# Counts of a sort moved under the first gathers, two heads per product, and one-hots on ScalarE, in a four-layer graph network

## The chip, the cores and the metric

The kernel runs on one core of a Trainium2 chip. The metric is the device time of one execution in microseconds (us), the median of several runs. Inputs and outputs lie in device memory; the whole network is one program.

## The reference, cut to what matters

There are 6250 nodes with 64 features and 200000 edges, each with a `src` and a `dst`; the edges come sorted by `dst`. Four graph layers follow one another, each in a residual layer norm:

```python
# L0, mean over neighbours
sums = segment_sum(xs[src], dst); out0 = sums / max(counts, 1)
# L1, attention with 4 heads; here i = src, j = dst of an edge
xh = (x @ lin_w.T).reshape(n, h, d)
ealpha = exp(leaky_relu(a_dst[i] + a_src[j], 0.2))
attn = ealpha / (segment_sum(ealpha, i)[i] + 1e-9)
out1 = segment_sum(attn[:, :, None] * xh[j], i).reshape(n, h * d) @ out_w.T + out_b
out1 = layernorm(elu(out1) + x)
# L2, edge convolution with a batch norm over edges; L3, typed gates and a softmax over edges
x = layernorm(x + out_k)          # after each of the four
```

L0, L2 and L3 sum by `dst`, the order that the edges come in. L1 sums by `src`, so the kernel sorts the edges by `src` itself.

## The kernel before, in words

Nodes stand in 49 windows of 128 (`OW` is 50, one more for padding). Edges stand in columns of 128; a window and its edges make pairs, padded to 1616 pair columns, which are worked on in 202 batches of 8 (two batches are a turn). `KP` is 1664 columns in 13 groups.

Each layer has a long gather phase: `mean` (L0), `attention` (L1), `edge_a` (L2), `gate_a` (L3). GpSimd (POOL in the profile) issues one indirect DMA for each of the 1616 pair columns (`gather_rows`, L291): it fetches 128 rows of a table by `idx_now`. DVE writes the eight indices of batch b + 2 when the rows of batch b have landed (`put_indices`, L312). DVE makes a one-hot `OH` of 128 x 128 for each column, and TensorE multiplies the one-hot with the gathered rows and so adds them up by node. The rings have two slots.

The phases that the change touches, in order:

- `order`: the edges' `src` and `dst` are loaded and turned into columns. DVE then makes, for each of 50 windows, a mask `order_IN` of 128 x 1664 (L646), and TensorE counts it with 13 one-column products (L606). DVE works out packed payloads (L652 to L663), copies the counts (L666), waits for four products with triangular and block matrices (L616), and makes from them the run lists `pick` (L676 to L686) and the table `jump` (L688 to L691). SP stores `pick` to `lists` (L583) and waits for it before the phase ends.
- `mean`: 202 batches in three stages, under each of which DVE does a piece of the sort. 25 turns of `ranks`: two windows a turn are masked (L840), scanned (L850) and merged (L853, a predicated copy). One turn that turns the ranks over. 52 turns of `spreads`, four 8-column pieces of the permutation each: DVE makes for each piece the one-hot of the low part `OHL` (128 x 1024, through L826), of the high part `OHH` (L860) and the values `MV` (L865), TensorE moves the payload with them (L933), and ACT copies finished blocks out (L752, L756). Then 23 turns of `rest` with the gathers alone. In `ranks` and `rest` DVE reads the row of numbers for `OH` from PSUM (`iotaPS` in bank 7), in `spreads` from SBUF (`iotaF`), since bank 7 is in use. ACT narrows `OH` to bf16 (L741), SP stores it.
- `norm1`, `merge`, `by_src`, `node1`: short phases that end the sort and make the table for `attention`.
- `attention`: for each batch DVE makes `AL` (L1376, L1377), ACT takes its exponential into `MSG` (L1326), DVE makes the transposed one-hot `OHT` (L1360), weighs the rows in four quarters (`weigh`, L1354) with adds of the batch before between them (`take_sums`, L1342), and makes the next batch's `OH` in two halves (L1346). TensorE spreads (L1415) and sums (L1431). The gather of batch b + 2 may be issued when the fourth `weigh` of batch b is done.
- `node2`: the 4 heads of each node are multiplied by a combined matrix `C1`, in 7 groups of 7 windows. Per group TensorE turns 28 blocks of 128 x 64 (L1531), ACT copies each head's 896 columns out of PSUM (L1464), TensorE multiplies 28 times with 64 rows (L1538), DVE adds a bias (L1492).

Nothing orders the engines but semaphores and the order in which each one's instructions are written.

## Time and profile before

| | us |
|---|---|
| median of 3 runs | 10580.41 |
| lowest, highest | 10576.5, 10591.1 |
| the profiled execution's own time | 10583.94 |
| its span in the trace | 10582.1 |

The profiled execution is 3.5 us over the median, 1.8 us of it outside the span. The page's first part gives each engine's busy time, its second the same in 40 slices of 265 us. The gather phases are read best with groups of instructions over one stretch, the short phases with instructions in order of time.

### The profile page before, as it was taken

Reading aid. Unit: us, or ns where it says so; the run is one execution under the profiler, and the core shown is the slowest. Engines: PE = TensorE matmul, PEld = TensorE weight load, DVE = VectorE, ACT = ScalarE, POOL = GpSimd, SP = SyncE. Lnnn points to the kernel's source line nnn. Section 1 sums busy time; section 2 is a strip of 40 time slices with the busy share of each in tenths; the row PEclk is TensorE's granted clock in tenths of the full one; section 3 lists DMA queues with packets and bytes.
Section 4 is the critical chain, followed back from the end, with each engine's and each line's share of the span. In section 5 each row is a group of like instructions: output and inputs, shape, how many; then the busy total and the mean of one; then the engine's idle time right before and its main releaser. Section 6 shows DMA issues by size and latency. Waiting matters only on the chain. (4 is left out here: it accounts for less than half of the span.)

```text
span 10582.1 us, 191436 instructions
## 1 busy us (share of the span) xinstructions
PE 6653.1 (63%) x56824; PEld 5640.3 (53%) x56825; DVE 6170.1 (58%) x9674; ACT 1326.1 (13%) x2258; POOL 6560.8 (62%) x6528
## 2 busy tenths in 40 slices
PE   4334444432588888888666666666677777777565
PEld 3334444432455555555555555555556666666465
DVE  4666666514566767676411111113878888888786
ACT  0221011110000000000100000002760000000053
POOL 0777777775377777777077777774007777777400
PEclk5555555555677777777555555555558888888755
DMA  1111111121122222222033323324753333333375
GB/s 30 46 46 46 45 46 45 47 52 36 41 50 50 51 49 50 49 51 45 15 77 78 77 78 77 77 77 126 241 166 104 104 104 104 104 104 104 100 242 153
DMA packets 567614, 842.88 MB, mean 80 GB/s; under 512 B 166602, under 2 KB 229100, under 8 KB 567560
## 3 DMA queue, kind: packets, MB, share of 16 engines
q1 hardware_dynamic: 332632, 514.90, 15.2%
q0 software_dynamic: 234928, 327.28, 14.3%
q8 instruction: 32, 0.52, 0.0%
q14 instruction: 22, 0.18, 0.0%
HBM read 652.22 MB, written 189.42 MB: 80 GB/s over the span
## 5 line engine op out<-in xcount | busy, mean ns | idle before, releaser
L291 POOL DMA_INDIRECT gate_a_G<-gate_table,idx_now x1616 | 1533.0, 949 | 1118.5 <-DVE idx_now L312 599.6
L291 POOL DMA_INDIRECT mean_G<-x_pad,idx_now x1616 | 1758.1, 1088 | 674.1 <-issue 509.7
L291 POOL DMA_INDIRECT attention_G<-att_table,idx_now x1616 | 1669.1, 1033 | 591.9 <-issue 502.0
L291 POOL DMA_INDIRECT edge_a_G<-edge_table,idx_now x1616 | 1536.8, 951 | 769.2 <-issue 470.1
L344 PE MATMUL PS<-mean_G,mean_OH 128*128 128x65 f32 x3232 | 741.6, 421 | 1127.3 <-DMA mean_G<-x_pad,idx_now 1125.6
L1431 PE MATMUL PS<-attention_MSG,attention_OH 128*128 128x260 f32 x3232 | 1219.7, 554 | 366.0 <-DVE parts L1342 365.9
L2110 PEld LDWEIGHTS PS<-parts,gate_a_OHT 128*128 128x128 bf16 x19392 | 1346.1, 112 | 109.0 <-issue 109.0
L312 DVE COPY idx_now<-src_idx 128x8 uint32 (+1 forms) x408 | 72.0, 177 | 2282.2 <-DMA edge_a_G<-edge_table,idx_now 1281.6
L2110 PE MATMUL PS<-parts,gate_a_OHT 128*128 x19392 | 1380.7, 244 | 0.0
L344 PEld LDWEIGHTS PS<-mean_G,mean_OH 128*128 128x128 f32 x3232 | 704.5, 330 | 1177.8 <-issue 1177.8
L1431 PEld LDWEIGHTS PS<-attention_MSG,attention_OH 128*128 128x128 f32 x3232 | 870.0, 284 | 650.4 <-DVE parts L1342 471.7
L1729 PE MATMUL PS<-parts,edge_a_OHT 128*128 x4848 | 582.6, 234 | 779.1 <-DVE edge_a_OHT L1686 778.7
L2053 DVE TENSOR_SCALAR gate_a_OHT<-PS,iotaT 128x1024 bf16<-128x1024 f32 x812 | 985.1, 1275 | 3.7 <-PE PS L2089 3.7
L1729 PEld LDWEIGHTS PS<-parts,edge_a_OHT 128*128 128x128 bf16 x4848 | 461.8, 108 | 884.5 <-issue 788.2
L1342 DVE TENSOR_TENSOR parts<-parts,PS 128x260 f32 x1616 | 674.5, 417 | 205.6 <-PE PS L1431 195.5
L1415 PE MATMUL PS<-parts,attention_OHT 128*128 x4872 | 587.8, 174 | 53.3 <-DVE attention_OHT L1360 51.6
L1354 DVE TENSOR_TENSOR attention_MSG<-attention_G,attention_MSG 128x512 f32<-128x512 f32 x808 | 554.6, 687 | 68.6 <-issue 68.1
L1740 PE MATMUL PS<-valid,edge_a_HS 128*64 (+1 forms) x3232 | 572.9, 246 | 5.1 <-ACT edge_a_SQ L1670 5.1
L1415 PEld LDWEIGHTS PS<-parts,attention_OHT 128*128 128x128 bf16 x4872 | 434.0, 96 | 252.0 <-issue 88.5
L1740 PE MATMUL PS<-valid,edge_a_SQ 128*64 (+1 forms) x3232 | 568.3, 245 | 0.0
L1740 PEld LDWEIGHTS PS<-valid,edge_a_HS 128*64 128x64 f32 x3232 | 530.3, 224 | 17.8 <-ACT edge_a_SQ L1670 5.1
L1740 PEld LDWEIGHTS PS<-valid,edge_a_SQ 128*64 128x64 f32 x3232 | 539.3, 227 | 0.0
(455 smaller groups left out, 8381.6 us busy)
## 6 DMA issues: line engine op xcount, KB each, us to landing
held<-gate_a_HS SPq DMA_DIRECT2D x202, 260.0 KB, 2.3
gate_b_HS<-held SPq DMA_DIRECT2D x202, 260.0 KB, 3.3
attention_KEYS<-key_flat SPq DMA_DIRECT2D x203, 256.0 KB
one_hots<-mean_OHB SPq DMA_DIRECT2D x202, 256.0 KB, 2.1
edge_a_KEYS<-key_flat SPq DMA_DIRECT2D x202, 256.0 KB, 3.9
held<-edge_a_HS SPq DMA_DIRECT2D x202, 256.0 KB, 2.1
edge_b_HS<-held SPq DMA_DIRECT2D x202, 256.0 KB, 3.4
edge_b_OH<-one_hots SPq DMA_DIRECT2D x202, 256.0 KB, 3.3
```

Of the source, the lines that this page charges most:

```text
L291: pool.indirect_dma_start(out=ring(s, u), out_offset=None, in_=table, in_offset=bass.IndirectOffsetOnAxis(ap=idx_now[:, s, u:u + 1], axis= ...
L312: nc.vector.tensor_copy(idx_now[:, s, :], idx[:, bass.ds(b * B, B)]).then_inc(idx_ready, 1)
L344: return nc.tensor.matmul(PS[:, bass.ds(a, width)], OH[:, s, u, :], rows, start=False, stop=True, skip_group_check=True)
L1342: nc.vector.tensor_tensor(to, to, bank(sums_bank[u])[:, 0:HA], ALU.add).then_inc(added, 1)
L1354: return nc.vector.tensor_tensor(MSG[:, s, us, 0:H * D].rearrange("p b (h d) -> p b h d", d=D), G[:, s, us, 0:D].unsqueeze(2).to_broadcast ...
L1415: ins = nc.tensor.matmul(bank(s)[:, u * H:(u + 1) * H], OHT[:, s, u, :], part1_at(at[u], c), start=(c == 0), stop=(c == 2))
L1431: nc.tensor.matmul(bank(sums_bank[u])[:, 0:HA], OH[:, s, u, :], MSG[:, s, u, :], start=True, stop=True).then_inc(agg_done, 1)
L1729: ins = nc.tensor.matmul(bank(s)[:, u * D:(u + 1) * D], OHT[:, s, u, :], part2_at(at[u], c), start=(c == 0), stop=(c == 2))
L1740: ins = nc.tensor.matmul(bank(4)[0:D, c:c + 1], t[:, s, u, :], one, start=False, stop=True, skip_group_check=True)
L2053: ins = nc.vector.tensor_scalar(OHT[:, s, r, :], codesPS, iotaT[:, r:r + 1], None, ALU.is_equal)
L2110: ins = nc.tensor.matmul(to.rearrange("p (k d) -> p k d", d=D), OHT[:, s, r, u * P:(u + 1) * P], mine[:, 0:r + 2:r + 1, :], start=(c == 0 ...
```

## The change

- `order` keeps the loading, the transposes and the payloads. The 50 masks, the counts, the four products, the run lists and the store of `lists` go into `mean`.
- `mean` gets a first stage of 13 turns (26 batches): in each batch DVE makes `OH` and two window masks, TensorE adds the batch and then counts two windows in bank 7. After 6 turns the first counts are copied out, after 13 the second, the four products follow one by one through bank 7, and DVE makes lists and `jump`; then `ranks` begin. SP stores `lists` between two stores of one-hots. `rest` shrinks from 23 turns to 10. The new stage reads `iotaF` from SBUF.
- In `spreads` every second `OHL` is made by ACT: eight activations `Abs(key - i)` of 128 x 128 into `AWAY`, then one `Relu(1 - AWAY)` of 128 x 1024. The low part is kept in f32 for that.
- In `attention` ACT makes `OH` in the same way; DVE's two halves are gone.
- In `node2` two heads are turned, copied and multiplied together: 14 transposes of 128 x 128, 2 copies and 14 products of 128 rows a group.

```diff
@@ mean, DVE
+                    def count(w, i):
+                        ring_free(dve, counted, w)
+                        nc.vector.tensor_scalar(IN[:, i, :], win16c, iotaF[:, bass.ds(w, 1)], None,
+                                                ALU.is_equal).then_inc(in_window, 1)
+
+                    def counts(t):
+                        for s in range(2):
+                            gathered(t * 2 + s, s, t)
+                            for i in range(2):
+                                count(t * 4 + (2 * s + i), i)
...
+                    with dve.Fori(SPLIT, COUNTS) as t:
+                        counts(t)
...
+                    dve.wait_ge(counted, 4 * COUNTS)
+                    nc.vector.tensor_copy(cnt16[:, CUT:OW, :], bank(7)[:, 0:(OW - CUT) * GROUPS]
+                                          .rearrange("p (w g) -> p w g", g=GROUPS)).then_inc(cnt_ready, 1)
+                    for r in range(4):
+                        to = (base, total)[r // 2].rearrange("p w g -> p (w g)")
+                        dve.wait_ge(totalled, r + 1)
+                        nc.vector.tensor_copy(to[:, r % 2 * HALF:(r % 2 + 1) * HALF],
+                                              bank(7)[:, 0:HALF]).then_inc(tot_taken, 1)
...
@@ mean, DVE, spread
-                        hot(OHL, s, b, iotaF[:, :], lo16).then_inc(low, 1)
+                        if s == 0:
+                            hot(OHL, s, b, iotaF[:, :], lo32).then_inc(low, 1)
@@ mean, ACT
+                    def low_hot(k):
+                        b = k * 2 + 1
+                        if not (isinstance(k, int) and k == 0):
+                            act.wait_ge(low_act, k)
+                            act.wait_ge(placed, b - 1)
+                        for u in range(B):
+                            ins = nc.scalar.activation(AWAY[:, u, :], iotaF[:, :], ACT.Abs,
+                                                       bias=lo32[:, bass.ds(b * B + u, 1)], scale=-1.0)
+                        ins.then_inc(away, 1)
+                        act.wait_ge(away, k + 1)
+                        nc.scalar.activation(OHL[:, 1], AWAY[:, :, :], ACT.Relu, bias=1.0,
+                                             scale=-1.0).then_inc(low_act, 1)
@@ mean, PE
+                    def tallies(t, first):
+                        for s in range(2):
+                            add(t * 2 + s, s, t)
+                            for i in range(2):
+                                tally(t * 4 + (2 * s + i), i, first)
...
@@ attention, ACT
+                    def one_hot(b, s):
+                        if not (isinstance(b, int) and b == 0):
+                            act.wait_ge(oh_ready, b)
+                        for u in range(B):
+                            ins = nc.scalar.activation(AWAY[:, u, :], iotaF[:, :], ACT.Abs,
+                                                       bias=by_src_key[:, bass.ds(b * B + u, 1)], scale=-1.0)
+                        ins.then_inc(away, 1)
+                        act.wait_ge(away, b + 1)
+                        if not (isinstance(b, int) and b < 2):
+                            act.wait_ge(agg_done, (b - 1) * B)
+                        nc.scalar.activation(OH[:, s], AWAY[:, :, :], ACT.Relu, bias=1.0, scale=-1.0).then_inc(oh_ready, 1)
...
                             nc.scalar.activation(MSG[:, s, :, H * D:HA], AL[:, s, :, :],
                                                  ACT.Exp).then_inc(exp_ready, 1)
+                            one_hot(b + 1, 1 - s)
@@ node2, PE
-                        for h in range(H):
-                            if h == 3:
-                                hold(pe, "tensor", xt_ready, g * H + 1)
+                        for h in range(H // 2):
                             for j in range(WG):
-                                at = (h % 3) * 2 * BANK + j * P
-                                ins = nc.tensor.transpose(PS[0:D, at:at + P], stage[:, j, h, :], ident[:, :])
+                                at = h * 2 * BANK + j * P
+                                ins = nc.tensor.transpose(
+                                    PS[:, at:at + P], stage[:, j, 2 * h:2 * h + 2, :].rearrange("p h d -> p (h d)"), ident[:, :])
...
                         for j in range(WG):
-                            for h in range(H):
+                            for h in range(H // 2):
                                 ins = nc.tensor.matmul(bank(6)[:, j * D:(j + 1) * D], XT[:, h, j * P:(j + 1) * P],
-                                                       C1[:, h, :], start=(h == 0), stop=(h == H - 1))
+                                                       C1[:, h, :], start=(h == 0), stop=(h == H // 2 - 1))
```

How the instructions stand, first on DVE at the end of `order` and the start of `mean`, before the change:

```order
L686 COPY order_pick<-order_upto 128x650
L688 COPY parts<-order_base 128x650
L689 TENSOR_TENSOR parts<-parts,order_base 128x50x12
L691 TENSOR_TENSOR parts<-parts,order_cnt 128x50x12
L573 UNCONDITIONAL_BRANCH
L815 UNCONDITIONAL_BRANCH
L312 COPY idx_now<-src_idx 128x8 x2
L819 MEMSET mean_G 128x16
L820 MEMSET PS 128x4096
L822 COPY PS<-iotaF 128x128
L840 TENSOR_SCALAR parts<-parts,iotaF 128x1664
L826 TENSOR_TENSOR mean_OH<-PS,key 128x1024
```

The same place in the changed kernel (L621 and L623 are the last of the payloads, L842 makes the window masks):

```order
L621 TENSOR_SCALAR parts<-parts 128x1664
L623 CAST parts<-parts 128x1664
L567 UNCONDITIONAL_BRANCH
L787 UNCONDITIONAL_BRANCH
L312 COPY idx_now<-src_idx 128x8 x2
L791 MEMSET mean_G 128x16
L792 MEMSET PS 128x4096
L795 TENSOR_TENSOR mean_OH<-iotaF,key 128x1024
L312 COPY idx_now<-src_idx 128x8
L842 TENSOR_SCALAR parts<-parts,iotaF 128x1664 x2
```

The first indices now stand right behind the payloads; the masks stand behind the first batch's indices. What DVE does between the last mask and the first rank, in the changed kernel (L862 and L867 wait for TensorE, L888 restores the numbers in bank 7):

```order
L862 CAST parts<-PS 128x338
L867 COPY parts<-PS 128x325 x4
L870 COPY parts<-parts 128x650
L871 SCALAR_TENSOR_TENSOR parts<-parts 128x650
L874 TENSOR_TENSOR parts<-parts 128x650
L875 TENSOR_TENSOR parts<-parts 128x650
L877 TENSOR_TENSOR parts<-parts,lists_blk 128x650
L879 COPY mean_pick<-parts 128x650
L882 COPY parts<-parts 128x650
L888 COPY PS<-iotaF 128x128
L809 TENSOR_SCALAR parts<-parts,iotaF 128x1664
```

This chain now stands ahead of the one-hot and the indices of the batches that follow. On ACT in the first turn of `attention`, before the change:

```order
L1221 UNCONDITIONAL_BRANCH
L1320 UNCONDITIONAL_BRANCH
L1326 ACT_TABLE_LOAD
L1326 ACTIVATE attention_MSG<-attention_AL 128x8x4 x2
L109 UNCONDITIONAL_BRANCH
```

Before, the exponentials of the first two batches follow each other. The same turn in the changed kernel (L1377 is `Abs`, L1383 `Relu`, L1390 the exponential):

```order
L1377 ACTIVATE attention_AWAY<-iotaF,parts 128x128 x8
L1383 ACTIVATE attention_OH<-attention_AWAY 128x1024
L1390 ACT_TABLE_LOAD
L1390 ACTIVATE attention_MSG<-attention_AL 128x8x4
L1377 ACTIVATE attention_AWAY<-iotaF,parts 128x128 x8
L1383 ACTIVATE attention_OH<-attention_AWAY 128x1024
L1390 ACTIVATE attention_MSG<-attention_AL 128x8x4
```

Nine activations now stand between one exponential and the next, with one table load ahead of them all.

## Rows read from the trace of the kernel before

**Rows 1.** The page: span, and busy time of each engine.

```profile
span 10582.1 us, 191436 instructions
PE 6653.1 (63%) x56824; PEld 5640.3 (53%) x56825; DVE 6170.1 (58%) x9674; ACT 1326.1 (13%) x2258; POOL 6560.8 (62%) x6528
```

**Rows 2.** Instructions in time order, `order`: start, duration (us), engine, line, operation [idle before].

```profile
99.60 0.17 DVE L623 MEMSET order_edge<- 2x128 uint32 x1 [0.58 <-PEq L477]
...
120.43 1.22 DVE L646 TENSOR_SCALAR order_IN<-order_win16c,iotaF 128x1664 bf16<-128x1664 bf16 x2
...
222.77 1.02 DVE L652 TENSOR_SCALAR parts<-parts 128x1664 int32<-128x1664 int32 x1
...
234.04 0.83 DVE L666 CAST order_cnt<-PS 128x650 bf16<-128x650 f32 x1
...
246.48 0.78 DVE L691 TENSOR_TENSOR parts<-parts,order_cnt 128x600 f32<-128x600 f32 x1
...
254.54 0.24 DVE L312 COPY idx_now<-src_idx 128x8 uint32<-128x8 uint32 x2 [7.28 <-PEq L218]
```

**Rows 3.** POOL's gathers by stretch (busy, mean ns, idle): 255:835, 860:2070, 2080:2530, 2820:5005, 5258:7312.

```profile
L291 POOL DMA_INDIRECT mean_G<-x_pad,idx_now x408 | 449.7, 1102 | 285.5 <-DVE idx_now L312 155.8 <-issue 123.9 <-PE PS L344 5.8
...
L291 POOL DMA_INDIRECT mean_G<-x_pad,idx_now x826 | 945.4, 1145 | 267.2 <-issue 267.2
...
L291 POOL DMA_INDIRECT mean_G<-x_pad,idx_now x357 | 337.0, 944 | 113.8 <-issue 111.1 <-PE PS L344 2.7
...
L291 POOL DMA_INDIRECT attention_G<-att_table,idx_now x1616 | 1669.1, 1033 | 591.9 <-issue 502.0 <-DVE idx_now L312 76.2 <-DVE attention_MSG L1354 13.7
...
L291 POOL DMA_INDIRECT edge_a_G<-edge_table,idx_now x1616 | 1536.8, 951 | 769.2 <-issue 470.1 <-DVE idx_now L312 252.9 <-DVE edge_a_HS L1694 46.3
```

**Rows 4.** One batch of `attention`, instructions in time order.

```profile
3517.22 0.68 DVE L1346 TENSOR_TENSOR attention_OH<-iotaF,parts 128x512 f32<-128x512 f32 x1
3517.46 1.26 POOL L291 DMA_INDIRECT attention_G<-att_table,idx_now  x1 [0.30 <-issue]
...
3518.29 6.12 PE L1431 MATMUL PS<-attention_MSG,attention_OH 128*128 128x260 f32 x16 [1.75 <-DVE parts L1342]
...
3522.95 0.17 DVE L312 COPY idx_now<-parts 128x8 uint32 x1 [1.93 <-DMA attention_G<-att_table,idx_now]
```

**Rows 5.** Groups by line and shape, whole span: busy us, mean ns, idle before.

```profile
L1354 DVE TENSOR_TENSOR attention_MSG<-attention_G,attention_MSG 128x512 f32<-128x512 f32 x808 | 554.6, 687 | 68.6 <-issue 68.1
L1346 DVE TENSOR_TENSOR attention_OH<-iotaF,parts 128x512 f32<-128x512 f32 x404 | 274.7, 680 | 0.0
L826 DVE TENSOR_TENSOR mean_OHL<-iotaF,parts 128x1024 f16<-128x1024 f32 x208 | 254.0, 1221 | 2.7
L1686 DVE TENSOR_SCALAR edge_a_OHT<-edge_a_KEYS,iotaT 128x1024 bf16<-128x1024 bf16 x202 | 98.6, 488 | 505.6 <-DMA edge_a_KEYS<-key_flat 505.6
L646 DVE TENSOR_SCALAR order_IN<-order_win16c,iotaF 128x1664 bf16<-128x1664 bf16 x50 | 32.5, 653 | 69.9 <-PE PS L606 69.9
```

**Rows 6.** The same view: `mean`'s sums on TensorE, and two ACT groups.

```profile
L344 PE MATMUL PS<-mean_G,mean_OH 128*128 128x65 f32 x3232 | 741.6, 421 | 1127.3 <-DMA mean_G<-x_pad,idx_now 1125.6 <-DVE mean_OH L826 1.7
...
L741 ACT CAST mean_OHB<-mean_OH 128x1024 bf16<-128x1024 f32 x202 | 210.8, 1044 | 1675.2 <-DVE mean_OH L826 1674.6
...
L752 ACT COPY mean_BLK<-PS 128x128 f32<-128x128 f32 x26 | 6.9, 266 | 273.3 <-PE PS L933 273.3
```

**Rows 7.** One group of `node2`, and the last phase's transposes and products of 128 rows.

```profile
5077.72 5.75 PE L1531 MATMUL PS<-ident,node_stage 128*64 128x128 f32 x28
...
5084.45 10.56 PE L1538 MATMUL PS<-node_C,parts 64*128 64x64 f32 x56 [0.99 <-ACT parts L1464]
5094.94 5.67 PE L1531 MATMUL PS<-ident,node_stage 128*64 128x128 f32 x28
...
10539.92 1.73 PE L2361 MATMUL PS<-ident,node_stage 128*128 128x128 f32 x7 [1.45 <-DVE node_stage L2346]
...
10542.64 3.25 PE L2365 MATMUL PS<-L,node_XT 128*128 128x64 f32 x14 [1.00 <-ACT node_XT L2329]
```

More of the change, by code:

```diff
@@ L778, in _ @@
                         spreads(j)
-                    def rest(t):
-                        for s in range(2):
-                            narrow(t * 2 + s, s, t)
                     with act.Fori(REST, TURNS) as t:
@@ L801, in _ @@
                     store(0)
-                    with sp.Fori(1, FIRST) as t:
+                    with sp.Fori(1, COUNTS) as t:
+                        store(t)
+                    sp.wait_ge(picked, 1)
+                    for h in range(P // LB):
+                        sp.dma_start(lists[0:LISTS, :].rearrange("(w g h) f -> h w g f", g=GROUPS, h=P // LB)[h:h + 1],
+                                     pick[h * LB:h * LB + 1], allow_slow_non_contiguous=True).then_inc(list_out, 16)
+                    with sp.Fori(COUNTS, FIRST) as t:
                         store(t)
@@ L874, in ranks @@
                             gathered(t * 2 + s, s, t, iotaPS)
-                            rank(t * 2 + s, s)
-                    ranks(0)
-                    with dve.Fori(1, RANKS) as t:
+                            rank(t * 2 + (s - 2 * COUNTS), s)
+                    ranks(COUNTS)
+                    with dve.Fori(COUNTS + 1, RANKS) as t:
                         ranks(t)
@@ L925, in plain, with move @@
                             add(t * 2 + s, s, t)
-                    def move(b, s, k, first, last):
+                    def move(b, s, half, k, first, last):
                         if first and not (isinstance(k, int) and k == 0):
                             pe.wait_ge(rows_ready, k)
-                        hold(pe, "tensor", low, b + 1)
+                        if s == 0:
+                            hold(pe, "tensor", low, half + 1)
+                        else:
+                            hold(pe, "tensor", low_act, half + 1)
                         pe.wait_ge(moving, b + 1)
```

224 lines of the change are left out of this document (110 added, 114 removed).

## The prediction

> **What bounds the kernel now.** I read the busy shares first [rows 1]: no engine is over 63% busy, so the bound differs from phase to phase. Next I read POOL's gathers, one stretch at a time [rows 3]. In each stretch the idle time is almost all "issue", 0.30 us a gather [rows 4], and busy plus idle fills the stretch: in the last stage of `mean` (337.0 + 113.8) / 357 x 8 = 10.10 us a batch, in the rank stage (449.7 + 123.9 + 5.8) / 408 x 8 = 11.36, in the spread stage (945.4 + 267.2) / 826 x 8 = 11.74, in `attention` 10.75 by the same sum without the 76.2 us that it waits for the first indices. So POOL's own stream is the bound of `mean` and `attention`. The reader should see that a single gather costs 944 ns where DVE does little, 951 in `edge_a`, but 1033, 1102 and 1145 where DVE runs operations with two inputs in SBUF. In time order a 0.94 us gather becomes 1.26 us when half a one-hot falls on it [rows 4]. DVE's work under the gathers is thus not quite free: it stretches POOL. TensorE waits 1.75 us a batch in `attention` and DVE 1.93 [rows 4]; both have room.
>
> Two places are not under POOL. In `order` DVE and TensorE count alone, with POOL idle [rows 2]. In `node2` TensorE, in a chain with one copy, is the bound [rows 7].
>
> **The change part by part.** The base is the profiled execution, 10583.9 us, 3.5 over the median.
>
> *Counts and lists out of `order`.* DVE's count loop runs from 120.43 to 222.77, 102.3 us. The chain from the counts' copy to the last of `jump` runs from 234.04 to 247.26, 13.2 us. Then 7.28 us pass to the first indices, since the phase waits for the store of `lists`; without it two barriers are left, at 0.58 us each by the one ahead of `order`, so 6.1 us go [rows 2]. The payloads' 11.3 us stay. Sum 121.6 us, all on the path, since POOL starts that much earlier: **-122**.
>
> *Counts under the gathers.* 26 batches that had the last stage's price get two masks and a one-hot with two SBUF inputs. The masks' kind (one bf16 input against a scalar, 653 ns for 1664 elements) is nearest to `edge_a`'s 488 ns for 1024, beside which 8 gathers cost 8 x 7 = 56 ns more [rows 3, 5]; by length 2 x 653 / 488 x 56 = 0.15 us. For two SBUF inputs `attention` gives 1616 x 89 ns = 144 us over 554.6 + 274.7 = 829 us of such operations, 0.17 us for each us, and the single sight 0.32 over 1.36 us of halves a batch, 0.23; at 0.2 the 1.22 us one-hot costs 0.25. So 0.40 x 26 = **+10**. The ends are 0 and, if a gather waited out all 2.53 us of DVE work, 66. I take the low side, since `edge_a`'s row is the same kind of operation. TensorE has 3.67 us of sums a batch [rows 6] and two windows at 102.3 / 50 = 2.05 us, so 7.8 of some 10.5: hidden, but the sums of the next batch have only 2.7 us of cover.
>
> *The new join between counts and ranks.* Let T be the landing of the last count batch. TensorE is done with sums and tallies at T + 7.8; copy 0.8; four products with copies through one bank, at about 1 us each, 4; the list chain from L676 on some 9.3; restoring numbers, a mask, a one-hot 2.2; the sums of the next batch 3.7: T + 28. Behind this chain on DVE stand the one-hot of batch 26 and the indices of batch 28, and POOL waits for both (the second through the sums). POOL would start batch 28 at about T + 19 (three batches after 25 started, at 10.3, less the 11.7 from start to landing). It runs dry for about 9: **+10**. Ends 0 and 20. SP's store of `lists` waits for the same chain with the one-hot stores queued behind it, but the next of them is needed only after that.
>
> *Half of `OHL` on ACT.* 104 operations of 1.221 us [rows 5] leave DVE: 127 us at 0.17 to 0.23 us of POOL time, 22 to 29: **-25**. Ends 0 and -45 (the batch's whole excess of 8 x 201 ns falling by more than this share). On ACT eight `Abs` at 0.27 us (a 128x128 copy) and a `Relu` at 1.04 (1024 elements) [rows 6] make 3.2 us; with the narrowing 4.3 of 11.5 us. TensorE wants the result after the sums and the even half; the work that hides it is the wait for the gather.
>
> *One-hots of `attention` on ACT.* 274.7 us of DVE work [rows 5] go from beside POOL: at 0.17, 47 us; at 0.23, 63: **-55**. Ends -25 and -76. ACT's 3.2 us come behind each exponential and are due a batch later. Nothing else gets late: TensorE's sums waited for an add on DVE that now comes 1.3 us earlier. Next in line is the fourth `weigh`, which frees the gather's slot and moves with the gather's landing.
>
> *Two heads per product.* A group lasts 5094.94 - 5077.72 = 17.2 us: 5.75 of transposes, 1.0 waiting for the copy, 10.56 of products. Blocks of 128x128 take 1.73 / 7 = 0.25 us, 128-row products 3.25 / 14 = 0.23 a pass [rows 7]. New: 14 x 0.25 + 1.0 + 28 x 0.23 = 10.9. Seven groups save 44 us, less 1 for the second copy of `C1`, and I take a little less, since the 128-row prices come from one short group: **-40**, ends -30 and -50. DVE's share and bias stay hidden under the products.
>
> Sum: -122 + 10 + 10 - 25 - 55 - 40 = -222, so 10362 for the profiled execution and 10358 against the median. I say **10360**.
>
> **A page that speaks against part of this.** [rows 3] show `edge_a`'s gathers at 951 ns beside its bf16 masks, 7 ns over the quietest stretch. The Trainium skill, "SBUF — State Buffer", section "Who interferes with whom", has it that a DVE operation in a two-port mode and GpSimd hold the shared port pair for a whole instruction, and the other fully blocks. By that rule the counts' masks would cost their full length; the trace of `edge_a` does not agree in size. The result that the rule would give is the first rival.
>
> **The rivals.**
>
> *Counts block the gathers.* Each count batch costs POOL the whole of the masks and one-hot, 66 us instead of 10: 10416. Against it is `edge_a`'s row; for it, that a gather beside a 0.68 us half grew by 0.32, half of the operation's length [rows 4]. 0.11.
>
> *The freed port time does not come back.* If the remaining `weigh` and `MV` operations fall on gathers more often, or TensorE's chain with the adds takes over in `attention`, 25 + 55 are lost: 10440. Against: DVE waits 1.93 us and TensorE 1.75 a batch. 0.11.
>
> *TensorE becomes the bound of the counts.* If sums and 26 tallies with their register work take 12.5 us instead of 10.5, 26 x 2 = 52 are lost: 10412. 0.06.
>
> *More.* DVE's ops leaving POOL nearer the high ends, the join hidden, -290 in all: 10294. 0.06.
>
> *ACT bounds `attention` (slower).* ACT's place is the exponential, which stands behind nine activations of the batch before. It binds when 0.23 + 1.04 + 8a exceeds 10.5 us, so from a = 1.15 us for one `Abs`, against 0.27 in the nearest row; to lose the 222 us the batch must grow by another 1.4 us or so, a = 1.33. Then the time is 10590 or more. For it is only that no row shows `Abs` with a bias from a column. 0.03, a third of it ending within the bound of no change.
>
> *It does not do what it says.* If the start of `mean` stays held by something else in `order`, -122 falls away and 10480 is left. The payloads end at 131.7 by the rows and nothing else is queued. 0.02.
>
> **How the numbers follow.** The forecast has 0.61, with its own range of 10315 to 10405 from the ends of the terms, not all at once. The range goes up to 10430, which takes in the first and the third rival, and down to 10310; left out are the second rival, the two last and most of "more", 0.2 together. A measurement of this kernel tells about 0.2% (21 us) from no change. All cases but ACT's are faster by more; faster 0.97, same 0.01, slower 0.02.
>
> **What would show it.** The first gather at about 133.5 us instead of 255.5; gathers in the first 26 batches at 0.95 to 1.0 us mean (1.2 for the first rival); one POOL gap near 10 us before batch 28; the spread stage at 11.5 us a batch and `attention` at 10.5, with a mean gather of 1.00 us; `node2` groups at 11 us; seven table loads as now. The forecast is wrong if the first of these holds and the end is still after 10430: then a stage grew, and its gathers' mean and idle time say whether by POOL's own time or by a wait.

## The result, and the profile after

The changed kernel takes 10409.83 us, the median of 4 runs (10392.05 to 10417.92), against 10582.31 us before on the same chip: a ratio of 0.9833, 95% interval 0.9818 to 0.9847. The forecast of 10360 us had the direction and a range that holds the time, and was 50 us too low.

The profiled execution of the kernel after is its fastest run (10392.05 us), 191.9 us under the profiled 10583.9 us of before. The page of after begins like this (as in [rows 1]):

```profile
span 10390.2 us, 195559 instructions
PE 6537.5 (63%) x56556; PEld 5578.3 (54%) x56557; DVE 5851.3 (56%) x9170; ACT 2357.2 (23%) x5007; POOL 6548.8 (63%) x6528
```

DVE lost 319 us of work, ACT gained 1031, and POOL, which set the pace, lost 12 in all. Where the 192 us went must therefore be read by stretch. First the start of `mean`, in time order (columns as in [rows 2]):

```profile
132.52 0.25 DVE L312 COPY idx_now<-src_idx 128x8 uint32<-128x8 uint32 x2 [0.85 <-PEq L218]
133.53 0.96 POOL L291 DMA_INDIRECT mean_G<-x_pad,idx_now  x1 [33.72 <-DVE idx_now L312]
```

The first gather stands at 133.53 us, where it stood at 255.54: 122.0 us earlier. Then POOL's gathers in the stretches of [rows 3]; ahead of them stands a new stretch, 133 to 401, in which the counts run. The others are the ranks (435 to 985), the spreads (1015 to 2230), the rest of `mean` (2265 to 2461) and `attention` (2751 to 4882):

```profile
L291 POOL DMA_INDIRECT mean_G<-x_pad,idx_now x209 | 202.3, 968 | 98.8 <-issue 61.5 <-DVE idx_now L312 33.7 <-PE PS L344 3.7
...
L291 POOL DMA_INDIRECT mean_G<-x_pad,idx_now x386 | 428.5, 1110 | 123.3 <-issue 117.8 <-PE PS L344 5.5
...
L291 POOL DMA_INDIRECT mean_G<-x_pad,idx_now x805 | 959.7, 1192 | 257.6 <-issue 257.6
...
L291 POOL DMA_INDIRECT mean_G<-x_pad,idx_now x156 | 148.2, 950 | 49.3 <-issue 48.1 <-PE PS L344 1.2
...
L291 POOL DMA_INDIRECT attention_G<-att_table,idx_now x1616 | 1613.1, 998 | 592.4 <-issue 503.4 <-DVE idx_now L312 76.2 <-DVE attention_MSG L1412 12.8
```

The reader should compare the mean of one gather with [rows 3]. Under the counts it is 968 ns, close to the 944 to 950 of the quietest stretch. In `attention` it fell from 1033 to 998. In the spread stage, where DVE lost one operation of seven in a batch, it **rose** from 1145 to 1192. From the starts of the gathers, eight to a batch:

| stretch | before | after | difference | forecast |
|---|---|---|---|---|
| first gather of `mean` | 255.54 us | 133.53 us | -122.0 | -122 |
| 26 batches with counts | 10.14 us a batch | 10.25 | +2.8 | +10 |
| join, 2 batches | 10.14 | 13.81 | +7.3 | +10 |
| 104 batches with spreads | 11.737 | 12.083 | **+36.0** | **-25** |
| ranks and rest of `mean` | | | +6 | 0 |
| `attention`, first to last gather | 2184.9 us | 2129.3 us | -55.6 | -55 |
| `node2`, last gather to the next phase's first | 252.9 us | 189.1 us | -63.8 | -40 |
| rest of the program | | | -3 | 0 |

Its rows sum to -192; `mean` as a whole grew by 52.4 us. The rows on counts and join set after's batches against the 10.14 us of the last stage of `mean` before.

Last, two groups of `node2` in after (as in [rows 7]):

```profile
4912.28 1.70 PE L1582 MATMUL PS<-ident,node_stage 128*128 128x128 f32 x14
4915.01 3.34 PE L1590 MATMUL PS<-node_C,parts 128*128 128x64 f32 x28 [1.04 <-ACT parts L1516]
...
4930.84 3.19 PE L1582 MATMUL PS<-ident,node_stage 128*128 128x128 f32 x14
4935.03 6.24 PE L1590 MATMUL PS<-node_C,parts 128*128 128x64 f32 x28 [0.99 <-ACT parts L1516]
```

From one group's start to the next, the same instructions take 5.9 us in the first pair and 10.2 in the second. The clock granted to TensorE was 1.00 of full speed in the first and 0.50 in the second. The group of 17.2 us in [rows 7] ran at 0.60.

### The profile page after: what moved, and what is told of

Same layout as the page of the kernel before. It is cut to its first block and busy times, and to the rows that moved or that the text cites. A ratio compares the mean times of both kernels' runs of the same rounds, so it can differ in the third digit from the quotient of the medians.

```text
span 10390.2 us, 195559 instructions
## 1 busy us (share of the span) xinstructions
PE 6537.5 (63%) x56556; PEld 5578.3 (54%) x56557; DVE 5851.3 (56%) x9170; ACT 2357.2 (23%) x5007; POOL 6548.8 (63%) x6528
## 5 line engine op out<-in xcount | busy, mean ns | idle before, releaser
L291 POOL DMA_INDIRECT mean_G<-x_pad,idx_now x1616 | 1806.0, 1118 | 556.5 <-issue 507.3
L291 POOL DMA_INDIRECT attention_G<-att_table,idx_now x1616 | 1613.1, 998 | 592.4 <-issue 503.4
L1483 PE MATMUL PS<-attention_MSG,attention_OH 128*128 128x260 f32 x3232 | 1193.9, 547 | 297.6 <-DVE parts L1407 297.6
L1722 ACT ACTIVATE edge_a_SQ<-edge_a_HS 128x512 f32<-128x512 f32 x202 | 127.1, 629 | 1940.4 <-DVE edge_a_HS L1746 1940.4
L2090 ACT ACTIVATE gate_a_Z<-gate_a_Z 128x512 f32<-128x512 f32 x202 | 127.3, 630 | 1929.2 <-DVE gate_a_Z L2123 1929.2
```

The lines of the kernel that those rows point to most:

```text
L291: pool.indirect_dma_start(out=ring(s, u), out_offset=None, in_=table, in_offset=bass.IndirectOffsetOnAxis(ap=idx_now[:, s, u:u + 1], axis= ...
L1483: nc.tensor.matmul(bank(sums_bank[u])[:, 0:HA], OH[:, s, u, :], MSG[:, s, u, :], start=True, stop=True).then_inc(agg_done, 1)
L1722: nc.scalar.activation(SQ[:, s], HS[:, s], ACT.Square).then_inc(sq_ready, 1)
L2090: nc.scalar.activation(Z[:, s, :, D:2 * D], Z[:, s, :, D:2 * D], ACT.Sigmoid).then_inc(gate_ready, 1)
```

## What the trace says of the spread stage

The question is why less work for DVE made the gathers beside it longer. Here are gathers of after and the DVE operations that were under way:

```profile
1511.92 1.23 DVE L835 TENSOR_TENSOR mean_MV<-mean_OHH,parts 128x1024 f16<-128x1024 f16 x1 [0.16 <-DVE mean_OHH L830]
1514.22 1.30 DVE L835 TENSOR_TENSOR mean_MV<-mean_OHH,parts 128x1024 f16<-128x1024 f16 x1 [0.15 <-DVE mean_OHH L830]
1515.45 1.21 DVE L795 TENSOR_TENSOR mean_OH<-iotaF,key 128x1024 f32<-128x1024 f32 x1
...
1512.28 1.68 POOL L291 DMA_INDIRECT mean_G<-x_pad,idx_now  x1 [0.30 <-issue]
1514.27 0.94 POOL L291 DMA_INDIRECT mean_G<-x_pad,idx_now  x1 [0.30 <-issue]
1515.52 1.96 POOL L291 DMA_INDIRECT mean_G<-x_pad,idx_now  x1 [0.30 <-issue]
```

The gather of 1512.28 starts while `MV` (1511.92 to 1513.15) is under way, and ends at 1513.96, 0.81 us after it. That of 1515.52 starts 0.07 us behind the one-hot `OH` (1515.45 to 1516.66) and ends at 1517.48, 0.82 us after it. That of 1514.27 starts 0.04 us behind an `MV` and takes its usual 0.94 us; there `MV` takes 1.30 in place of 1.23.

So **the theory**: a gather that starts while DVE is 0.05 us or more into an operation with two inputs in SBUF waits for the end of that operation and then needs 0.81 us; one that starts earlier goes first. Both numbers are read from these traces. I applied this to all 1616 gathers of `mean`. It gives 227 of the 233 us by which they exceed 944 ns in the trace of before, and 270 of 280 in after, with a mean error of 6 and 10 ns. By operation, the waits behind `MV` grew from 81 us in before to 161 in after. The cause stands in the rows' brackets: with the second `OHL` gone from between two products, DVE waits for its own results (0.15 to 0.23 us a time), and that moves the second `MV` to where it begins just ahead of a gather. A wait costs nearly all of `MV` (1.05 us) there, where before the gather met it late: in after's spread stage 80 gathers begin just 0.05 us behind `MV`, and all of them wait.

The Trainium skill, "SBUF — State Buffer", section "Who interferes with whom", has this rule: a DVE instruction with two SBUF inputs contends with a GpSimd instruction that reads SBUF, through a port pair that is an exclusive lock, and the order of issue decides which of the two is blocked. For a gather behind a DVE operation the rows agree, to 0.01 us. For a DVE operation behind a gather they show nearly no wait: an `MV` of before that begins 0.5 to 1.6 us behind a gather's start takes 1.22 us at every place. The section also reports that a `tensor_tensor` did not stall the transfers that GpSimd issues; here it does, for a gather that takes its indices from SBUF, and the measurement decides.

Operations with one input can hold a gather too. Between `ranks` and `spreads` DVE converts 128x1664 integers. In after:

```profile
1007.36 1.03 DVE L911 CAST parts<-parts 128x1664 f32<-128x1664 int32 x1
...
1007.75 1.45 POOL L291 DMA_INDIRECT mean_G<-x_pad,idx_now  x1 [0.30 <-issue]
```

The gather ends 0.81 us behind the conversion (1008.39 + 0.81 = 1009.20), and so it does in each of the 14 traces (0.81 or 0.82). The window masks, with one input of 16 bits, do the same:

```profile
166.07 1.22 DVE L842 TENSOR_SCALAR parts<-parts,iotaF 128x1664 bf16<-128x1664 bf16 x2
...
167.15 0.95 POOL L291 DMA_INDIRECT mean_G<-x_pad,idx_now  x1 [0.30 <-issue]
```

This gather begins 0.14 us ahead of the second mask's end (167.29) and ends 0.81 us behind it.

**The rival** is the prediction's own price: DVE's work costs the gathers in proportion to its time. A second rival is that ACT's traffic slowed them, a third that the f32 keys of the low part or the new places of the tiles did.

## The experiments

All runs stand beside runs of the kernel before on the same chip (10579 to 10585 us). The times of before, after, e1, e10 and e11 are medians of four runs; each of the others is a single run. The three columns on the right come from one profiled execution of each kernel. The spread stage is the mean of 100 batches from the third on; `attention` and `node2` are as in the table above. Where kernels share a stage, the columns show how far they scatter: 12.08 to 12.10 for the spreads of after, e7 and e8, and 10.54 to 10.56 for `attention` in the ten kernels that have it as in after.

| kernel | us | spreads, us a batch | `attention`, us a batch | `node2`, us |
|---|---|---|---|---|
| before | 10582.31 | 11.74 | 10.82 | 252.9 |
| after | 10409.83 | 12.10 | 10.54 | 189.1 |
| e1_low_on_dve | 10367.76 | 11.78 | 10.55 | 195.8 |
| e2_idle_acts | 10379.45 | 11.77 | 10.56 | 208.2 |
| e3_swap | 10308.36 | 11.36 | 10.56 | 183.2 |
| e4_act_all | 10347.45 | 11.60 | 10.56 | 193.6 |
| e5_after_spaced | 10344.83 | 11.56 | 10.54 | 198.2 |
| e6_all_spaced | 10354.81 | 11.59 | 10.56 | 198.4 |
| e7_weigh_spaced | 10425.92 | 12.09 | 10.68 | 198.9 |
| e8_node2_old | 10449.17 | 12.08 | 10.56 | 246.6 |
| e9_after_paused | 10343.72 | 11.50 | 10.56 | 198.7 |
| e10_all_paused | 10310.72 | 11.13 | 10.55 | 208.1 |
| e11_both_paused | 10177.02 | 10.49 | 10.24 | 204.8 |
| e12_after_paused4 | 10242.86 | 10.63 | 10.56 | 182.8 |

**Undo the half on ACT (e1_low_on_dve).** From after, every `OHL` is made on DVE again.

```diff
-                        if s == 0:
-                            hot(OHL, s, b, iotaF[:, :], lo32).then_inc(low, 1)
+                        hot(OHL, s, b, iotaF[:, :], lo32).then_inc(low, 1)
```

> The changed kernel with every low one-hot OHL of the spread stage back on DVE; ScalarE makes none there. In the changed kernel a batch of that stage takes 12.10 us, 0.36 more than before, though DVE had 1.22 us less to do in it. Theory, the port: a gather that starts while DVE works on an operation with two SBUF inputs waits until that operation ends, so what counts is where in a gather the operations begin, not how long they are in sum; with seven operations in the old order the stage goes back to 11.7 us a batch, 104 x 0.36 = 37 us are gained, near 10372 us. Rival, ScalarE's traffic to SBUF slows POOL: also 11.7. Rival, the f32 low keys or the new places of the tiles: stays at 12.1, near 10410.

Measured: 10367.76 us, ratio to before 0.9801 (0.9784 to 0.9817), 42 us less than after. The gathers of the stage are back at 1150 ns, against 1192:

```profile
L291 POOL DMA_INDIRECT mean_G<-x_pad,idx_now x800 | 920.2, 1150 | 257.7 <-issue 257.7
```

It follows that this part of the change cost 0.32 of the 0.36 us a batch by which the stage had grown. The third rival falls with it: e1 keeps the f32 keys and the tiles' places, which leaves them 0.04 us a batch at most.

**ACT works, but for nothing (e2_idle_acts).** As e1, and ACT makes its half all the same, into a spare tile that nobody reads.

```diff
-                        nc.scalar.activation(OHL[:, 1], AWAY[:, :, :], ACT.Relu, bias=1.0,
+                        nc.scalar.activation(SPARE[:, :, :], AWAY[:, :, :], ACT.Relu, bias=1.0,
```

> As e1_low_on_dve, and ScalarE still makes its eight Abs and one Relu a batch, into a spare tile that nobody reads. Port theory: as e1, 11.7 us a batch, since ScalarE takes no part. Rival, ScalarE's traffic slows POOL: 12.1 us a batch or more, near 10410.

Measured: 10379.45 us, of which `node2` makes up 12 more than in e1. The spread stage takes 11.77 us a batch, as without ACT's work, though ACT did all of it:

```profile
L729 ACT ACTIVATE mean_AWAY<-iotaF,parts 128x128 f16<-128x128 f32 x832 | 253.7, 387 | 0.0
...
L733 ACT ACTIVATE mean_SPARE<-mean_AWAY 128x1024 f16<-128x1024 f16 x104 | 109.9, 1056 | 3.3
```

The rival of ACT's traffic falls.

**The other half on ACT (e3_swap).** ACT makes the first `OHL` of each pair in place of the second. DVE has exactly the work that it has in after, in another order.

```diff
-                        b = k * 2 + 1
+                        b = k * 2
```

> The changed kernel, but ScalarE makes the low one-hot of the first of a batch's two pieces and DVE that of the second: as much work for each engine as in the changed kernel, in another order (OHH MV OHL OHH MV OH). Port theory, each gather's wait worked out from the order and the durations of the rows: 11.8 us a batch, near 10380. Rivals, traffic of ScalarE or the new keys and places: 12.1, no change.

Measured: 10308.36 us; 11.36 us a batch, 0.74 less than after, with a mean gather of 1098 ns against 1192. The gathers of the stage:

```profile
L291 POOL DMA_INDIRECT mean_G<-x_pad,idx_now x800 | 878.8, 1098 | 256.8 <-issue 256.8
```

The proportional price knows no difference between e3 and after, so it cannot explain the 0.74 us. The stage came out lower than I had expected; most of its batches fall into two sorts, 10.6 to 10.8 and 11.6 to 11.8 us, one wait of about 1 us apart.

**All of it on ACT (e4_act_all).** No `OHL` on DVE.

```diff
-                        if s == 0:
-                            hot(OHL, s, b, iotaF[:, :], lo32).then_inc(low, 1)
...
-                                low_hot((j * 4 + q) * 2 + s)
+                                for i in range(2):
+                                    low_hot((j * 4 + q) * 4 + (2 * s + i), i)
```

> ScalarE makes all low one-hots; DVE has 2.45 us less to do in a batch than before the change. Linear theory of the prediction (a fixed share of DVE's time): 11.74 - 0.5 = 11.2 us a batch. Port theory, worked out as for e3: 12.2 us, or 11.1 if the first operation falls 0.05 us later on a gather, the order standing near an edge. ScalarE's traffic theory: over 12.4, since its work doubles.

Measured: 10347.45 us; 11.60 us a batch, **more** than e3, with 127 us less work for DVE. Again there are two sorts of batches, 10.9 and 12.05 us, with hardly one between them (but for one in 14, which holds a break of 2 us in POOL's stream). One of each, with the operation that decides:

```profile
1512.32 1.22 DVE L833 TENSOR_TENSOR mean_MV<-mean_OHH,parts 128x1024 f16<-128x1024 f16 x1 [0.15 <-DVE mean_OHH L828]
1512.44 1.92 POOL L291 DMA_INDIRECT mean_G<-x_pad,idx_now  x1 [0.30 <-issue]
...
1524.42 1.30 DVE L833 TENSOR_TENSOR mean_MV<-mean_OHH,parts 128x1024 f16<-128x1024 f16 x1 [0.15 <-DVE mean_OHH L828]
1524.46 0.94 POOL L291 DMA_INDIRECT mean_G<-x_pad,idx_now  x1 [0.30 <-issue]
```

A product 0.12 us ahead of the gather costs it 0.98 us; one 0.04 ahead costs it nothing. The price is a step, set by hundredths of a microsecond.

**A delay by a write (e5, e6, e7).** If the theory holds, idle time put on DVE must help. In e5_after_spaced and e6_all_spaced (from e4) a write to a spare tile stands ahead of each product:

```diff
                         dve.wait_ge(high, b + 1)
+                        nc.vector.memset(IDLE[:, :], 0.0)
```

In e7_weigh_spaced (from after) three such writes stand between the four weighing products of `attention`:

```diff
                             for q in range(4):
+                                if q > 0:
+                                    nc.vector.memset(IDLE[:, q - 1, :], 0.0)
                                 weigh(s, q).then_inc(msg_ready if q == 3 else part_ready, 1)
```

> After, with one thing added: a write of 128x460 zeros to a spare tile, on DVE, ahead of each product MV in the spread stage (208 of them). It reads nothing and costs DVE about 0.4 us each time. Theory (a gather waits for the end of a DVE operation with two SBUF inputs if that operation had begun at least 0.05 us before it, and then needs 0.81 us more): in after the product starts 0.05 to 0.36 us ahead of a gather, so that the gather waits for nearly all of it; 0.4 us later it starts behind that gather's start, and a batch falls from 12.10 us to about 10.5, the kernel from about 10,410 us to about 10,240. Rival (what DVE does beside the gathers costs them in proportion to its time): DVE's time with two inputs is as before, the write adds 0.8 us a batch, so 12.1 us a batch or up to 0.2 more, and 10,410 to 10,430 us.

> The kernel e4_act_all (every one-hot OHL of the spread stage on ACT; 10,347 us) with a write of 128x256 zeros to a spare tile, on DVE, ahead of each product MV, about 0.22 us. Theory of the waited-out operation: e4's batches take 10.9 or 12.05 us by whether the products start 0.04 us or 0.05 us and more ahead of a gather; 0.22 us later all of them start behind the gather's start and end at the next one's, so that every batch takes 10.2 to 10.4 us: about 10,210 us. Rival (proportion): 11.6 us a batch as in e4 or a little more, 10,350 us.

> After, with a write of 128x300 zeros to a spare tile, on DVE, between the four weighing products of a batch in attention (three writes of about 0.25 us a batch, 202 batches). Theory: the second product starts 0.1 us ahead of a gather now and the gather (1.26 to 1.4 us there) waits it out; 0.25 us apart the four products stand 1.2 us from each other, near the 1.25 us of the gathers, each inside the time in which a gather is under way: the batch falls from 10.54 us to 10.2 to 10.3, some 50 to 65 us in all, about 10,350 us. Rival: the products come up to 0.75 us later for PE and the sums, and the batch keeps its 10.54 us or grows: 10,410 us to 10,560 us.

Measured: 11.56 and 11.59 us a batch in the spread stage, 10.68 in `attention`. All three miss, and the theory as I had put it does not explain the rows. First e6, then e7:

```profile
1514.89 0.27 DVE L834 MEMSET mean_IDLE<- 128x256 f32 x1
1515.08 1.16 DVE L835 TENSOR_TENSOR mean_MV<-mean_OHH,parts 128x1024 f16<-128x1024 f16 x1
...
1514.98 2.07 POOL L291 DMA_INDIRECT mean_G<-x_pad,idx_now  x1 [0.30 <-issue]
```

```profile
3511.51 0.31 DVE L1445 MEMSET attention_IDLE<- 128x300 f32 x1
3511.73 0.63 DVE L1413 TENSOR_TENSOR attention_MSG<-attention_G,attention_MSG 128x512 f32<-128x512 f32 x1
...
3511.46 1.71 POOL L291 DMA_INDIRECT attention_G<-att_table,idx_now  x1 [0.30 <-issue]
```

The gather starts 0.10 and 0.27 us *ahead* of the two-input operation and still ends 0.81 us after it (1516.24 + 0.81 = 1517.05; 3512.36 + 0.81 = 3513.17). So a product that follows a write without a gap claims its port before its recorded start. In e6 a gather that starts up to 0.08 us behind the write's start goes free, and one at 0.10 waits for the product; no gather ended 0.81 us after a write. Whether the write holds the port too, and why the product's claim comes so early, stays open. The delay has to be an idle one.

**An idle delay (e9_after_paused, e10_all_paused).** DVE writes one element to a spare tile and waits for it, twice ahead of each product in e9 (from after), once in e10 (from e4); e10 also makes the weighing products wait for the sum ahead of them.

```diff
                         dve.wait_ge(high, b + 1)
+                        nc.vector.memset(IDLE[:, 0:1], 0.0).then_inc(paused, 1)
+                        dve.wait_ge(paused, b + 1)
...
                             for q in range(4):
+                                if q > 0 and not first:
+                                    dve.wait_ge(added, (b - 1) * B + q + 2)
```

> After, with a pause ahead of each product MV in the spread stage (208): DVE writes 128x1 zeros to a spare tile and waits for that write, twice, about 0.44 us in all. The delay is that of e5_after_spaced; but between the last write and the product DVE stands idle, where there the product followed the write without a gap. Theory (in e5 the gather waited for the write and the product as for one operation, since the product had been issued behind the write; a product behind an idle DVE claims its port only as it starts): the product now starts 0.1 to 0.4 us behind a gather's start, and a batch falls from 12.10 us to 10.4 to 10.7, about 10,240 us in all. Rival 1 (in e5 it was the delay itself that did not help): 11.56 us a batch as there, 10,345 us. Rival 2 (in proportion to DVE's time): 12.1 us a batch, 10,410 us.

> The kernel e4_act_all with one such pause (about 0.22 us) ahead of each product MV, and in attention a wait between the weighing products until the sum ahead has been written, which sets them 1.24 us apart, as the gathers are, in place of 0.94. The two stages are read apart. Theory: the spread stage takes 10.2 to 10.4 us a batch, as against 11.60 in e4 and in e6_all_spaced; attention 10.2 to 10.3 us a batch, as against 10.54 in after and 10.68 in e7_weigh_spaced: 10,347 - 135 - 55 = about 10,160 us. Rivals: the delay brings nothing (11.6 us and 10.5 us, 10,350 us), or the products that come later hold up PE and the sums, and a batch of attention grows by up to 0.9 us (10,340 to 10,400 us).

Measured: e9 11.50 us a batch, e10 11.13 and 10.55 in `attention` (10310.72 us, ratio 0.9741, 0.9724 to 0.9757). Both miss, and the rows say by what. The pauses are shorter than I took them to be. In e9, after two of them:

```profile
1511.40 0.69 DVE L832 TENSOR_TENSOR mean_OHH<-iotaF,parts 128x512 f16<-128x512 f32 x1
1512.15 0.06 DVE L837 MEMSET mean_IDLE<- 128x1 f32 x1
1512.28 0.06 DVE L839 MEMSET mean_IDLE<- 128x1 f32 x1
1512.50 1.22 DVE L841 TENSOR_TENSOR mean_MV<-mean_OHH,parts 128x1024 f16<-128x1024 f16 x1 [0.16 <-DVE mean_IDLE L839]
...
1512.61 1.93 POOL L291 DMA_INDIRECT mean_G<-x_pad,idx_now  x1 [0.30 <-issue]
```

From the start of `OHH` to that of `MV` it is 1.10 us, against 0.84 in after: 0.25 for two pauses, not 0.44, and the product still stands 0.11 us ahead of the gather. In e10 one pause gave 0.12 us and left some products 0.05 ahead (1512.07 against 1512.12, which took 1.99). In `attention` the products stood 1.06 us apart, not 1.24.

Most of e10's waits in the spread stage have a second reason. Of the 107 us by which its gathers exceed 944 ns, 76 lie behind the one-hot `OH`, which now begins just ahead of a gather:

```profile
1059.59 1.22 DVE L797 TENSOR_TENSOR mean_OH<-iotaF,key 128x1024 f32<-128x1024 f32 x1
1059.62 2.01 POOL L291 DMA_INDIRECT mean_G<-x_pad,idx_now  x1 [0.30 <-issue]
```

Of these 73 gathers 37 began only 0.03 or 0.04 us behind `OH`, where the theory lets them go, and waited. `OH` follows a product without a gap, as the product follows the write in e6. For such operations the 0.05 us of the theory doesn't hold; why is open here too.

**The pauses set by that measure (e11_both_paused, e12_after_paused4).** e11 is e10 with two pauses ahead of a product, and two besides the wait in `attention` (shown); e12 is e9 with four.

```diff
                                     if not first:
                                         dve.wait_ge(added, (b - 1) * B + q + 2)
+                                    nc.vector.memset(IDLE[:, 0:1], 0.0).then_inc(paused, 1)
+                                    dve.wait_ge(paused, b * 6 + ((q - 1) * 2 + 1))
+                                    nc.vector.memset(IDLE[:, 1:2], 0.0).then_inc(paused, 1)
+                                    dve.wait_ge(paused, b * 6 + ((q - 1) * 2 + 2))
```

> As e10_all_paused, with the pauses set by what its trace shows one of them to be worth (0.12 us, not 0.22): two ahead of each product MV in the spread stage, so that the product starts 0.25 us later than in e4_act_all, 0.06 to 0.2 us behind a gather's start in place of 0.05 ahead of it; and in attention two of them besides the wait between the weighing products, which sets them about 1.31 us apart in place of 1.06, each begun inside a gather's time. Theory (a gather waits for the end of a DVE operation with two SBUF inputs that has begun 0.05 us or more ahead of it): 10.2 to 10.4 us a batch in the spread stage (e10: 11.13) and 10.2 to 10.3 in attention (e10: 10.55), some 85 and 55 us less than e10_all_paused: 10,170 us, 10,150 to 10,200. Rivals: the pauses bring nothing beyond e10 in either stage (11.1 and 10.55 us, 10,310 us); or the 1.1 us by which the last weighing product comes later holds up the sums, so that a batch of attention takes 10.6 to 11.6 us (10,230 to 10,440 us).

> After with four pauses ahead of each product MV in the spread stage in place of e9_after_paused's two: 0.5 us each time in place of 0.25, and nothing else changed. In e9's trace the first product still starts 0.10 us ahead of a gather, which waits it out (1.93 us). Theory: 0.25 us later the product starts 0.14 us behind that gather's start and ends at the next one's; the batch falls from 11.50 us to 10.6 to 10.8, about 10,260 us in all, though DVE has 0.5 us a batch more to do than in e9 and 1 us more than in after. Rival (the longer pauses only add to DVE's time): 11.5 us a batch or more, 10,340 us and up.

Measured: e11 10177.02 us (10170.86 to 10184.42), ratio to before 0.9616 (0.96 to 0.9632); 10.49 us a batch in the spread stage, a little over the 10.2 to 10.4 expected, and 10.24 in `attention`. e12 10242.86 us and 10.63 us a batch. The gathers of e11's spreads, of its `attention`, and of e12's spreads:

```profile
L291 POOL DMA_INDIRECT mean_G<-x_pad,idx_now x800 | 791.0, 989 | 257.7 <-issue 243.4 <-PE PS L344 14.3
...
L291 POOL DMA_INDIRECT attention_G<-att_table,idx_now x1616 | 1553.2, 961 | 592.4 <-issue 486.3 <-DVE idx_now L312 76.6 <-DVE attention_MSG L1415 29.6
```

```profile
L291 POOL DMA_INDIRECT mean_G<-x_pad,idx_now x800 | 806.5, 1008 | 256.2 <-issue 240.9 <-PE PS L344 15.2
```

e12 differs from after by nothing but pauses on DVE (eight one-element writes and the waits for them, 1 us a batch), and its one run is 167 us faster, 149 against the profiled run of after; its mean gather fell from 1192 to 1008 ns. That settles the cause: neither the time nor the kind of DVE's operations changed, only where they begin. e11 beats both kernels.

**The old `node2` in after (e8_node2_old).** The transposes, copies and products of one head each are put back; three of the lines:

```diff
-                        for h in range(H // 2):
+                        for h in range(H):
...
-                            for h in range(H // 2):
+                            for h in range(H):
                                 ins = nc.tensor.matmul(bank(6)[:, j * D:(j + 1) * D], XT[:, h, j * P:(j + 1) * P],
-                                                       C1[:, h, :], start=(h == 0), stop=(h == H // 2 - 1))
+                                                       C1[:, h, :], start=(h == 0), stop=(h == H - 1))
```

> After with the node2 phase as it was before (one head per transpose and product, eight evictions a group). By the trace of before a group takes 17.2 us at the half clock where after takes 10.2; eight groups, so 45 to 64 us more than after, by how long the granted clock stays at the full level in either run: 10,450 to 10,475 us. From attention's last gather to the next phase's first: 253 us as before, against 189 us in after's profiled run (208 us in the run of e2_idle_acts, whose groups all ran at the half clock).

Measured: 10449.17 us, `node2` 246.6 us. A group has its old two parts:

```profile
4922.71 5.34 PE L1583 MATMUL PS<-ident,node_stage 128*64 128x128 f32 x28
4929.08 10.99 PE L1590 MATMUL PS<-node_C,parts 64*128 64x64 f32 x56 [1.03 <-ACT parts L1516]
```

The expectation is wrong in two points: there are seven groups, not eight, and the group of 17.2 us in before ran at a granted clock of 0.60, not at half speed. Against the twelve kernels with the new form, after among them (182.8 to 208.2 us), two heads per product save 38 to 64 us. The spread among those comes with the clock. The seven groups took 53.3 us in after and 71.7 in e2. Over the stretches below, which hold them, the mean granted clock was 0.73 of full speed in after and 0.50, the lower level of 1.2 GHz, in e2 (columns: stretch, its length, busy time of PE, PEld, DVE, ACT and POOL, granted clock, DMA share, GB/s):

```profile
4905.00:4965.00 60.00, 46.05 (x294) 43.77 (x294) 19.79 (x15) 16.41 (x16) 0.00 (x0) 0.73 0.00 0
```

```profile
4875.00:4955.00 80.00, 64.48 (x294) 61.48 (x292) 21.47 (x16) 16.78 (x16) 0.00 (x0) 0.50 0.00 0
```

Both run the same instructions with the same waits of 1.0 us; what raised the clock in one run and not in the other no row shows. That the three untraced runs of after (10405 to 10418 us) lie above the traced one for this reason fits in size, but is only argued.

## Why the prediction was right, and where it was wrong

*Right: the bound.* POOL's stream set `mean` and `attention` before and after; no other engine took over in any of the kernels.

*Right: counts and lists out of `order`* (-122.0 for -122) and *the join* (+7.3 for +10). The join's gaps are two, of 5.08 and 2.94 us, where I had one of 9.

*Right in size, by luck of place: counts under the gathers* (+2.8 for +10). The mean gather took 968 ns, so the first rival's 66 us did not come. But its mechanism holds: all 25 gathers that began inside a mask ended 0.81 to 0.83 us behind the mask's end. They lost nothing because they began in its last 0.11 to 0.19 us. Nearly all of the +2.8 lies with 25 other gathers, in whose first 0.37 us a mask began: 22 of them ended 0.12 us behind that mask's end, up to 1.14 us after their start.

I had taken the low price from `edge_a`'s mean of 951 ns. Gather by gather that stage of before shows the same wait:

```profile
6078.23 0.49 DVE L1686 TENSOR_SCALAR edge_a_OHT<-edge_a_KEYS,iotaT 128x1024 bf16<-128x1024 bf16 x1 [5.23 <-DMA edge_a_KEYS<-key_flat]
6078.34 1.20 POOL L291 DMA_INDIRECT edge_a_G<-edge_table,idx_now  x1 [0.30 <-issue]
```

The gather ends at 6079.54, 0.82 us behind the mask's end at 6078.72. Of the 129 gathers that begin inside a mask with over 0.14 us of it left, 116 wait it out in this way; the other 13 begin within 0.1 us of its start. But most meet it late, with 0.2 us left in the mean, and so the mean of all gathers hides the wait. The Trainium skill, "SBUF — State Buffer", section "Who interferes with whom", has it that a DVE operation in a two-port mode that issues first fully blocks GpSimd; the prediction set that aside by `edge_a`'s mean, but for a gather that begins inside a mask the rows agree with it. Whether the masks run in that mode no row shows.

*Wrong: half of `OHL` on ACT* (+36.0 for -25). The failing step is the price, "127 us at 0.17 to 0.23 us of POOL time". It was a mean over all positions of the operations in `attention`, and took the cost to follow DVE's time. The cost is a wait, full or none, by where an operation begins (e3, e4, e12). Its lower end, 0, was no bound either: I left out a loss though nothing excluded it, and the operations that stay behind move up when one is taken out. My second rival named this ("the remaining `weigh` and `MV` operations fall on gathers more often"), at 0.11, but priced it as the gain of both stages lost (25 + 55), not as a stage that grows.

*Right in size, and for a reason that is half right: `attention`* (-55.6 for -55). By the rule of the waited-out operation, 49 us of before's 144 us over 944 ns lay behind the one-hot halves; they are gone in after. So the size came out, but not because it goes with DVE's time: the 79 us behind the weighing products stayed at 78, and e11, which only moved these, left 23.

*Right mechanism, size off: `node2`* (-63.8 for -40). I had priced a group at 10.9 us; it measured 10.2 at the lower clock, with a saving of 45 in e2, whose groups all ran at it (252.9 - 208.2), and 5.9 where after's run had the higher one. The forecast had no clock in it, so what the saving has over 45 is luck.

The sum missed by 30 us in the profiled execution (57 in `mean`, less 24 in `node2`, less 3 elsewhere), and by 50 against the median. That the range holds the time is in part luck: its upper end left room for rivals that did not come, and the growth of the spread stage, which no case had, took that room.

Two smaller slips in the prediction's working changed nothing. Its 10.75 us a batch for `attention` leaves out the 13.7 us of waiting for the fourth `weigh` as well; by its own sum it is 10.82. And to lose 222 us over 202 batches a batch of `attention` must grow by 1.1 us, not 1.4.

## What to carry to other kernels

Where two engines share a port and one runs a steady beat, don't price the other's work by its length: lay both out in time and look at where each operation begins against the beat. Taking work away shifts what stays, and can cost more than it frees; a pause of a quarter of a microsecond on an engine with idle time can be worth more than moving its work. Measure a pause in the trace before counting on it.

## What the runs showed that I had not expected

- The edge is sharp: in after's spread stage 16 of 21 gathers that start 0.04 us behind a two-input operation go free (0.94 us), and all 80 at 0.05 wait it out (2.00 us).
- A two-input operation that follows a write directly can hold up gathers that start up to 0.27 us before it (e7).
- A write of one element and the wait for it delay DVE's next operation by 0.12 us, though the write itself lasts 0.06.
- A mask with one 16-bit input, and a conversion of integers, hold up a gather that begins inside them just as a two-input operation does (ends 0.81 to 0.83 us behind them); how much that costs is a matter of where the gather begins.
- A batch can take one of two times, 10.9 or 12.05 us, in the same stage of the same run (e4).
